# Packed constants, slot pads written during dispatch, and the first layer's normalized rows and values kept in SBUF

**Profile.** How to read it: one execution, slowest core, us unless ns; L and a number is a source line. 1 busy time by engine, 2 the same in 40 slices (tenths; PEclk the granted TensorE clock), 3 DMA queues, 4 the chain that set the end, 5 groups by cost and what they waited for, 6 DMA issues and landing times. The chain is left out here.

```text
span 2948.6 us, 62784 instructions
## 1 busy us (share of the span) xinstructions
PE 2609.3 (88%) x15822; PEld 1819.0 (62%) x15822; DVE 1905.1 (65%) x4691; ACT 1415.5 (48%) x2269; POOL 1236.8 (42%) x1750
## 2 busy tenths in 40 slices
PE   4649999999999968999957289999999998899998
PEld 2425555545455547999956156666666665799998
DVE  3678888888888822322237578888888885233344
ACT  1306666666666642222235046666666665344433
POOL 1031121211212124553011268888888886355423
PEclk9969999999999988999965589999999999999999
DMA  6843434444444446665269188888888884777765
GB/s 232 272 96 66 74 66 77 70 73 72 68 76 67 75 181 195 212 209 177 69 172 300 32 190 198 192 195 191 196 190 197 190 197 119 205 228 231 218 181 156
DMA packets 502080, 457.24 MB, mean 155 GB/s; under 512 B 119824, under 2 KB 361328, under 8 KB 499696
## 3 DMA queue, kind: packets, MB, share of 16 engines
q1 hardware_dynamic: 449232, 367.05, 52.0%
q0 software_dynamic: 20000, 55.68, 5.2%
q10 hardware_dynamic: 32768, 33.57, 4.5%
HBM read 216.94 MB, written 111.21 MB: 111 GB/s over the span
## 5 line engine op out<-in xcount | busy, mean ns | idle before, releaser
L1565 DVE TENSOR_REDUCE d_maxima<-d_ps_m 128x1 f32<-128x512 f32 x1024 | 676.0, 687 | 104.4 <-PE d_ps_m L1638 94.5
L1530 ACT ACTIVATE d_probs<-d_ps_s 128x1024 f32<-128x1024 f32 x512 | 503.7, 1022 | 369.3 <-PE d_ps_s L1619 369.3
L2191 ACT ACTIVATE d_probs<-d_ps_s 128x512 f32<-128x512 f32 (+1 forms) x704 | 365.2, 563 | 237.3 <-PE d_ps_s L2390 236.4
L1638 PE MATMUL d_ps_m<-d_k,d_q 96*128 96x512 f32 x1024 | 397.7, 432 | 19.6 <-DVE d_ps_o L1546 19.1
L1498 POOL DMA_INDIRECT slots_in<-d_rows,d_index x128 | 124.0, 969 | 691.0 <-DMA d_rows<-xn 632.0
L1070 PEld LDWEIGHTS c_ps_y<-c_down,c_hT 128*128 128x128 f32 x3328 | 403.4, 193 | 9.2
L1070 PE MATMUL c_ps_y<-c_down,c_hT 128*128 128x128 f32 x3328 | 406.3, 275 | 0.0
L1058 PE MATMUL c_ps_h<-c_xT,c_up 128*128 128x256 f32 x1664 | 402.6, 386 | 0.0
L1106 POOL DMA_INDIRECT routed<-c_y,c_tags x288 | 277.2, 962 | 291.8 <-DVE c_y L1241 216.3
L2281 DVE CUSTOM_DVE_ANT_0 d_masked<-d_ps_m,mask 128x384 f32<-128x384 f32 (+1 forms) x512 | 298.3, 621 | 113.7 <-PE d_ps_m L2415 111.4
L1638 PEld LDWEIGHTS d_ps_m<-d_k,d_q 96*128 96x128 f32 x1024 | 196.0, 192 | 275.7 <-DVE d_maxima L1565 220.9
(11 more groups left out here) (292 smaller groups left out, 3476.5 us busy)
## 6 DMA issues: line engine op xcount, KB each, us to landing
d_qk<-d_parts SPq DMA_DIRECT2D x768, 128.0 KB
c_down<-in_down SPq DMA_DIRECT2D x152, 256.0 KB, 2.9
d_x<-d_x_parts ACTq DMA_DIRECT2D x192, 128.0 KB
c_up<-in_up SPq DMA_DIRECT2D x76, 258.0 KB, 3.1
c_up<-in_up SPq DMA_DIRECT2D x76, 256.0 KB, 2.7
c_rows<-slots_in SPq DMA_DIRECT2D x144, 132.0 KB, 2.6
d_q<-q SPq DMA_DIRECT2D x128, 128.0 KB
slots_in<-w_pads POOLq DMA_DIRECT2D x9, 1056.0 KB, 5.6
```

The lines of the kernel that those rows point to most:

```text
L1530: act.activation(probs[:, offset % PROBS, 2 * pair:2 * pair + 2, 0:wide], pair_scores(kb, pair), ACT.Exp, scale=L.scale).then_inc(exps, 1)
L1565: dve.tensor_reduce(maxima[:, h, qb:qb + 1], ps_m[r][:, :], AX.X, ALU.max).then_inc(drained, 1)
L1638: mm = pe.matmul(bank[:, 0:wide], q[g][0:M_ROW, h, qb * P:(qb + 1) * P], k[g][0:M_ROW, h, 0:wide], start=True, stop=True)
L2191: act.activation(probs[kb][:, i * heads:(i + 1) * heads, :], ps_s[r][:, 0:heads * wide].rearrange("p (h n) -> p h n", h=heads), ACT.Exp, s ...
```

**Timings so far.**

- runs, median (lowest to highest): 2948.99 us (2947.78 to 2950.20)
- profiled execution, its time / its span: 2950.31 us / 2948.6 us
- mean granted TensorE clock: 0.941 of full
- busy PE / DVE / ACT / POOL: 2609.3 (88%) / 1905.1 (65%) / 1415.5 (48%) / 1236.8 (42%) us
- DMA, whole span: 457.24 MB, mean 155 GB/s
- slot fills in the first stage: 9 of 1056.0 KB each, 5.6 us from issue to landing
- attention, 320 to 1000 us: PE busy 654.61, DVE 590.28, ACT 422.36, POOL 130.59 of 680 us

**Reference program.**

```python
xn = _layernorm(x, axis=-1)
s = L0_attention(xn)            # 16 heads of 8; q and k are each multiplied by Wp per head
g = silu(L0_experts(xn))        # top 2 of 8 routed experts, one shared, plus xn
x = x + s * g
xn = _layernorm(x, axis=-1)
s = L1_attention(xn)            # causal, 16 heads with a latent of 32, rotary tables
g = silu(L1_experts(xn))        # top 2 of 8 with normalized weights, plus 0.1 of a shared one
x = x + s * g
```

**Change tried.**

- The constants come in four arrays, packed on the host, with one DMA each (three issued by SP, one by ACT). The first four weight products wait only for the first pack.
- The slot fills move from the first block to the dispatch, in 18 pieces of half the size; their two buffers are cleared in the first block.
- `prepare` writes normalized rows and values into SBUF tensors that hold all 16 batches, and no longer stores them. The transposed batch has two PSUM banks; TensorE projects the queries first, then turns the next batch, then does the router, the keys and the values; VectorE normalizes and measures ahead.
- `attend` stores the normalized rows with four DMAs at its start, on the queue of the query and key loads and ahead of them. The probabilities take the normalized rows' memory, so ScalarE waits for those stores before its first exponential, as SP does before its first load of a row tile. GpSimd copies the values of a unit from SBUF in place of a DMA.
- The clearing of the query and key buffers (zeros, and two rows of -1) moves from GpSimd memsets to ScalarE copies of a constant array. The unused score mask buffer goes.

```diff
-def fill_slots(pool, L, pads, filled, zeroed, numbered):
+def fill_slots(pool, L, pads, filled, numbered, fills):
...
-    pool.memset(pads[:, :, :, :], 0.0).then_inc(zeroed, 1)
-    pool.wait_ge(zeroed, 1)
-    for z in range(FILLS):
+    for z in range(fills):
...
 load_constants:
             def _(sp):
-                for out, src in loads:
-                    sp.dma_start(out[:, :], src).then_inc(loaded, 16)
+                sp.dma_start(packed["folds0"][:, :], d["folds0"]).then_inc(folds0_in, 16)
+                sp.dma_start(w["first"][:, :], d["first"]).then_inc(kept_in, 16)
+                sp.dma_start(w["kept"][:, :], d["kept"]).then_inc(kept_in, 16)
+            @block.scalar
+            def _(act):
+                act.dma_start(packed["folds1"][:, :], d["folds1"]).then_inc(folds1_in, 16)
...
-                dve.wait_ge(loaded, 16 * len(loads))
+                dve.wait_ge(folds0_in, 16)
                 dve.tensor_tensor(bd["wp"][:, :], t["wpx"][:, :], t["mask8"][:, :], ALU.mult).then_inc(ready, 1)
+                leave(range(EARLY))
+                dve.wait_ge(folds1_in, 16)
...
-                fill_slots(pool, layer, pads, filled, pads_zero, numbered)
+                pool.memset(w["pads"][:, :, :, :], 0.0)
+                pool.memset(w["v0"][:, :, :, :, HD:VC].rearrange("p b t h c -> p (b t h) c"), 1.0)
...
 prepare, SP:
+                load(0)
+                load(1)
+                for b in range(BATCH):
+                    if b + 2 < BATCH:
+                        load(b + 2)
+                    for j in range(2):
+                        store_parts(b, j)
 prepare, VectorE:
+                measure(0)
+                norm(0)
+                measure(1)
+                for b in range(BATCH):
+                    if b + 1 < BATCH:
+                        norm(b + 1)
+                    if b + 2 < BATCH:
+                        measure(b + 2)
+                    split(b, 0)
+                    dve.wait_ge(routed, b + 1)
+                    dve.tensor_copy(w["logits"][:, b * TPB:(b + 1) * TPB, :], ps_r[:, :, :]).then_inc(logits_done, 1)
+                    split(b, 1)
+                    dve.wait_ge(v_mm, b + 1)
+                    dve.tensor_tensor(v[:, b, :, :, 0:HD],
...
 prepare, TensorE:
+                turn(0)
+                for b in range(BATCH):
+                    pe.wait_ge(xT_done, b + 1)
+                    project(b, 0)
+                    if b + 1 < BATCH:
+                        turn(b + 1)
...
+                        mm = pe.matmul(ps_r[:, t, :], xT[:, b % 2, t * P:(t + 1) * P], L.wr[:, :],
...
+                    project(b, 1)
...
+                        mm = pe.matmul(ps_v[:, t, :], xT[:, b % 2, t * P:(t + 1) * P], L.wv[:, :],
...
 attend, SP:
-                    sp.dma_start(v[:, g], v_view[bass.ds(b, 1), :, :, g * GH:(g + 1) * GH, :].rearrange(
-                        "o p t h c -> (o p) t (h c)")).then_inc(qk_in[g], 16)
...
+                            sp.wait_ge(normed_out, 16 * NORMED)
...
+                for c in range(NORMED):
+                    tiles = slice(c * BATCH // NORMED, (c + 1) * BATCH // NORMED)
+                    sp.dma_start(normed_view[c], w["xn0"][:, tiles].rearrange("p b t n -> p (b t) n")
+                                 ).then_inc(normed_out, 16)
                 for g in range(3):
-                    if USED < M_ROW:
-                        sp.wait_ge(cleared, 2 * (1, 2, GROUPS)[g])
+                    sp.wait_ge(cleared, 2 * GH * (g + 1))
                     load(0, g)
 attend, GpSimd:
-                        pool.memset(k[g][0:M_ROW, :, :].bitcast(F32), 0.0).then_inc(cleared, 1)
-                        pool.memset(q[g][0:M_ROW, :, :].bitcast(F32), 0.0).then_inc(cleared, 1)
...
-                    pool.memset(k[g][M_ROW:M_ROW + 2, :, :].bitcast(F32), -1.0).then_inc(minus_one, 1)
+                def copy_v(b, g):
...
+                    pool.tensor_copy(v[:, g].rearrange("p t h c -> p t (h c)"),
+                                     w["v0"][:, bass.ds(b, 1), :, g * GH:(g + 1) * GH, :].rearrange(
+                                         "p o t h c -> p (o t) (h c)")).then_inc(v_in, 1)
+                for g in range(3):
+                    copy_v(0, g)
+                fill_slots(pool, L, w["pads"], slots_filled, pads_numbered, FIRST_FILLS)
                 pool.wait_ge(dispatched, 1)
...
+                    if kb == LOAD_AT and inside(at(b, offset + 3 * TPB)[4], UNITS) and not (
+                            isinstance(u, int) and u < 0):
+                        copy_v(*at(b, offset + 3 * TPB)[0:2])
 attend, ScalarE:
+                for g in range(GROUPS):
+                    for tile, rows in ((k, M_ROW + 2), (q, M_ROW)):
+                        for h in range(GH):
+                            act.activation(tile[g][0:rows, h, :], w["unused_rows"][0:rows, :], ACT.Copy
+                                           ).then_inc(cleared, 1)
+                act.wait_ge(normed_out, 16 * NORMED)
 attend, TensorE:
-                pe.wait_ge(minus_one, GROUPS)
+                pe.wait_ge(cleared, 2 * GH * GROUPS)
...
                     if kb == 0:
+                        pe.wait_ge(v_in, u + 1)
```

More of the change, by code:

```diff
@@ L51 @@
 FILLS = 9
+FIRST_FILLS = 18
+PACKS = {
+    "folds0": (("wqT", P), ("wkT", P), ("wpx", P), ("mask8", P), ("bq", 1), ("bk", 1)),
+    "folds1": (("q2lx", HEADS * LAT), ("kv2lx", HEADS * LAT), ("mask32", HEADS * LAT), ("wqkx", P), ("mask32x32", P),
+               ("cqb", 1), ("ckb", 1), ("q2lbx", 1), ("kv2lbx", 1), ("rot", P), ("kv2lrep", P), ("l2orep", P),
+               ("cv", P), ("cvb", P), ("kv2lb", P), ("l2obx", P), ("cprojb", P)),
+    "first": (("wv0", P), ("bv0", P), ("wr0", E), ("unused_rows", SEQ)),
+    "kept": (("ident", P), ("tri", P), ("cprojT", P), ("wcq", P), ("wck", P), ("wr1", E), ("bqk", 1),
+             ("cos", HEADS * LAT), ("sin", HEADS * LAT)),
+}
+LATENT_ROWS = ("kv2lrep", "l2orep", "kv2lb")
 M_ROW = 96
@@ L95, in part_runs, with pack_width, unpacked @@
     return runs
+def pack_width(pack):
+    return sum(width for _, width in PACKS[pack])
+def unpacked(tensor, pack):
+    parts, at = {}, 0
+    for name, width in PACKS[pack]:
+        parts[name] = tensor[0:LAT if name in LATENT_ROWS else P, at:at + width]
+        at += width
+    return parts
 class Layer:
@@ L167, in fill_slots, with load_constants @@
     for i in range(2):
-        pool.wait_ge(filled[i], 16 * ((FILLS + 1 - i) // 2))
-def load_constants(nc, layer, d, w):
+        pool.wait_ge(filled[i], 16 * ((fills + 1 - i) // 2))
+def load_constants(nc, d, w):
     with ExitStack() as ctx:
         sb, psum, sem = alloc(nc, ctx)
[L175 to L178, removed]
+        folded, copied, ready = sem("w_folded"), sem("w_copied"), sem("w_ready")
+        folds0_in, folds1_in, kept_in = sem("w_folds0_in"), sem("w_folds1_in"), sem("w_kept_in")
+        masks_zero = sem("w_masks_zero")
         ps = [psum(f"w_ps{i}") for i in range(2)]
[L180 to L192, removed]
+        packed = {n: sb("t_" + n, [P, pack_width(n)]) for n in ("folds0", "folds1")}
+        t = {**unpacked(packed["folds0"], "folds0"), **unpacked(packed["folds1"], "folds1")}
+        kv2lb, cprojb = t["kv2lb"], t["cprojb"]
         bd = {n: sb("bd_" + n, [P, P]) for n in ("wp", "v")}
@@ L272, in _ @@
                 latent_weights(dve)
-                for i, (m, n, _, evacuate, _) in enumerate(folds):
-                    dve.wait_ge(folded, i + 1)
-                    evacuate(dve, ps[i % 2][0:m, 0:n])[-1].then_inc(copied, 1)
+                leave(range(EARLY, len(folds)))
             @block.tensor
             def _(pe):
-                pe.wait_ge(ready, BUILT)
+                pe.wait_ge(ready, 1)
                 for i, (m, n, products, _, chained) in enumerate(folds):
+                    if i == EARLY:
+                        pe.wait_ge(ready, BUILT)
+                    if i == len(folds) - 1:
+                        pe.wait_ge(kept_in, 32)
                     wait(pe, copied, i if chained else i - 1)
@@ L321, in prepare @@
         rstd = sb(f"a{l}_rstd", [P, 2, TPB])
[L322 to L327, removed]
         xT = sb(f"a{l}_xT", [P, 2, SEQ])
-        v = sb(f"a{l}_v", [P, 2, TPB, HEADS, VC])
-        parts = sb(f"a{l}_parts", [P, 2, BUFS, 2, SEQ], F32R)
-        ps_x = psum(f"a{l}_ps_x")
+        parts = sb(f"a{l}_parts", [P, 2, 2, 2, SEQ], F32R)
+        ps_x = [psum(f"a{l}_ps_x{s}") for s in range(2)]
         ps_r = psum(f"a{l}_ps_r")[:, 0:TPB * E].rearrange("p (t e) -> p t e", e=E)
         ps_v = psum(f"a{l}_ps_v")[:, :].rearrange("p (t n) -> p t n", n=P)
[L334 to L340, removed]
-        x_in = [S(f"x_in{s}") for s in range(2)]
[L343 to L349, removed]
+        ps_j = [[psum(f"a{l}_ps_j{j}{s}") for s in range(2)] for j in range(2)]
+        x_in = [S(f"x_in{s}") for s in range(2)]
+        part_out = [[S(f"{n}_out{s}") for s in range(2)] for n in "qk"]
```

(186 more changed lines are left out.)

257 lines of the change are left out of this document (40 added, 217 removed).

**Forecast.** The prediction took transfers to bound the constants stage and, with DMA engines busy 0.89 to 0.91, the preparation. Gains of 21 and 25 us less 2 us at dispatch made 44 us, so 2905 us, range 2885 to 2929.

**After the run.** Run time stayed within half a per cent, down by 0.43%.

The changed kernel takes 2936.96 us (median of five runs, 2933.62 to 2941.66) against 2949.46 us for the kernel before (five runs): 12.5 us less, ratio 0.9957, 95% interval 0.9943 to 0.997. The forecast of 2905 us, range 2885 to 2929, missed it.

What follows compares the result with a forecast made beforehand.

Steps and rivals of the forecast that it cites:

- Constants: forecast -21: First stage, constants and weight products: with packed loads and the slot fills gone, it ends near 23 us, minus 21 us.
- Preparation: forecast -25: Preparation of 16 batches: 1.28 MB a batch instead of 1.83 MB takes the stage from 123 to 98 us.
- The lower clock: Follow-up rival, preparation: the new order of TensorE's products, with its clock at 0.78 for 0.91, sets the pace; no chance given.
- Dispatch: forecast +2: Dispatch up to first-layer attention: perhaps 4 us gained, 6 us charged for a late start, 2 us lost on balance.
- The start of attention was charged 6 us: Start of attention: 9.7 MB of fills and 4.2 MB of normalized rows fall into dispatch's 35 us, costing 6 us.
- The gain was put at 4 us: Dispatch: VectorE's copy of 3.38 us against GpSimd's clearing should shrink, giving perhaps 4 us.
- Attention: forecast 0: From attention on: nothing changes, except that small copies on GpSimd replace the value loads; no time charged for them.
- The strongest way to the other side: Slower case, about 2956 us: fills delay first loads 25 us or more, preparation keeps 7.3 us a batch, TensorE clock low; slower 0.05.

**Why the prediction was wrong.**

**The main cause.** The change gained 23.7 us in its first stage and lost 19.7 us in the preparation, because VectorE now takes the statistics of a batch two ahead, right behind a load that SP issues only after the last batch's stores, and its queries and keys are split behind that wait. The next load stands behind the stores of those queries and keys. So load, statistics, split, stores and next load follow one another in a ring, and one turn of it, 8.76 us, serves one batch. The wait for the loads grew from 5.2 to 52.3 us. Issuing each load one batch earlier, with nothing else altered, took the wait to 3.0 us, the preparation from 142.7 to 111.9 us and the kernel from 2936.96 to 2907.66 us. Putting the old order of work back in VectorE, ScalarE and TensorE, with the rest of the change kept, gave a preparation of 122.5 us and 2915.15 us in all. Moving the statistics to the end of VectorE's turn ended the wait for the loads too (3.0 us), but the preparation took 155.1 us: other waits took its place, 36.2 us for the rounded keys and 22.3 for the router products. So the ring is what the changed kernel waits in, and not every way out of it gains.

**Constants: forecast -21, measured -23.7.** Right in size. The packs landed by 9.3 us; the products took their 11 us. That the transfers bound this stage before fits a DMA share of 0.90 in its first 29 us. But the change took away both the slot fills and the 35 separate loads, whose issue kept SP until 25.1 us, and no run separates the two.

**Preparation: forecast -25, measured +19.7. This step failed, twice.** First, it held that the transfers bound the stage, from a DMA share of 0.89 to 0.91, and so that fewer bytes mean less time. They did not bound it. With the loads one batch earlier and the stores of rows and values put back, the DMA engines are busy 0.99 of a stretch at 305 GB/s, and the stage takes 111.8 us against 111.9 without those stores. The kernel before took 123.0 us for the same bytes. With the old order of work and without the stores the stage takes 122.5 us, but at a lower TensorE clock (0.76 for 0.91 in a stretch of 40 us, and 93.1 us of busy time for 77.3 in 122 us, for the same products), so this run alone would not decide it. What bound the stage before is inferred: VectorE's longest wait there was 28.3 us for the rounded keys, which come to it through TensorE and ScalarE. No run lifted that wait. The Trainium skill warns of the reading by busy share ("Perfetto Trace Analysis", "Identifying the Most-Contended Engine"): for DMA it goes by the utilization of HBM bandwidth in place of occupancy, since 16 engines make occupancy misleading. The trace agrees: 0.90 of busy share went with 273 GB/s, and 305 GB/s were to be had.

Second, it took the new order as neutral and counted 98 us from VectorE's 78 us of work plus some waits. It did not follow one load through the two orders. The diff shows SP's load of batch b+2 behind the stores of batch b-1, and VectorE's statistics of b+2 ahead of the splits of b, so the ring closes once a batch, where it closed once for two batches before. Its turn of 8.76 us is a load of 4.23 us, 1.20 of statistics, 0.80 to the first store and 2.53 in which SP issues four stores. In the kernel before a load took 3.5 us and the other steps about as long as here, so an estimate of some 8 us a batch could have been made from its trace.

**The lower clock was not the cause.** TensorE's granted clock in the stretch from 60 to 100 us fell from 0.91 to 0.78. With the early loads it is 0.91 again, without a change to TensorE's work. With the old order of work it is 0.76, lower than in the changed kernel, and the preparation is still 20 us shorter.

**Dispatch: forecast +2, measured -2.8.** The start of attention was charged 6 us for fills and stores that share the DMA engines; it cost nothing, the first score product comes 0.58 us after VectorE's last step of the dispatch begins, as it did before. The gain was put at 4 us, from the copy of probabilities that ran beside GpSimd's clearing. That copy did go from 3.38 to 0.19 us once the clearing was on ScalarE, but all of it went into a wait of 3.60 us for count products. The 2.8 us came from a step that was not named: the copies and additions of the running sums, from the counts to the end of the sums 8.65 us before and 5.83 after, which in the kernel before ran while GpSimd set two rows to -1 for 7.13 us. So the gain has the size of the forecast by luck, as its reason was another. The Trainium skill states a reason that both may have ("GPSIMD Engine Reference", "1. Specifications"): GpSimd shares its SBUF interfaces with VectorE, and VectorE instructions in a 2-port mode or with two SBUF inputs contend for them. The durations are in line with it, though no run here separates this from the rest of the change.

**Attention: forecast 0, measured +3.1.** With the changed attention it takes 871.0 to 872.1 us in six profiled executions, and 869.0 in one of the kernel before. The small copies on GpSimd that replace the value loads were to cost nothing; whether it is they that cost the 2 to 3 us stays open.

**The strongest way to the other side** was named as a preparation that keeps its 7.3 us a batch while the fills hold back the first loads of attention. The preparation went further, to 8.8 us a batch, and those loads were not late: a worse order, not a late start, was the danger.

**What to carry to other kernels.**

When a loop is reordered to look further ahead, move its loads ahead by as much: follow one buffer from the instruction that frees it, through the issuing engine's order, to the first reader, and add up the ring. A DMA share near 0.9 does not say that bytes set the time; look at what the engines wait for, and at whether more GB/s are reached elsewhere. Moving a load to another queue helps little when its place in the order is what makes it late: with the loads issued by GpSimd at the same point, the preparation took 137.5 us for 142.7.

**What the runs showed of the hardware.**

A load of 256 KB landed 2.8 us after its issue with the early loads and 4.1 us when it was issued right behind the stores on the same queue; on GpSimd's queue, held to the same point, it took 4.4 us. With the early loads and the stores of rows and values put back it took 4.6 us, at no cost to the stage (111.8 us for 111.9). The DMA engines moved 305 GB/s at a share of 0.99 with no cost to the engines' pace, where 273 GB/s at 0.90 had looked like a limit. A copy of 128x64 on VectorE took 3.38 us beside GpSimd's clearing and 0.19 us without it; one of 128x16 took 1.53 us and 0.17.
